# Sums over sample rows as two 64-row matmuls, and a ring of five banks

## The diff under test

The sums over sample rows of a tile are two matmuls instead of one: rows 0 to 63 with the 160 columns of samples 0 to 3, and rows 64 to 127 with those of samples 4 to 7. The blocks of `xbd` that are left out hold zeros. Each writes a bank of its own, and ScalarE's copy reads both in one instruction. Transposes and dense layers use the first of the two banks. The additional bank is taken from the ring, which has five now, and at the end of the kernel the second half of the second hidden layer goes to the second sums bank.

```diff
--- before.py
+++ after.py
@@ -39,7 +39,9 @@
 NQ = (NF + FQ - 1) // FQ
 ACT_Q = [0, 2, 4, 5, 7, 9]
 DVE_Q = [1, 3, 6, 8]
-NR = 6
+NR = 5
+
+PARTS = 2
 NSLOT = sum(min(FQ, NF - FQ * q) for q in ACT_Q)
 HID1, HID2 = 512, 256
 ND = 16
@@ -136,7 +138,8 @@
 
         ring = ps("ring", [P, NR, 512])
         cur0_ps = ps("cur0_ps", [P, 512])
-        aux = ps("aux", [P, 512])
+        sums = ps("sums", [P, PARTS, 512])
+        aux = sums[:, 0, :]
 
         w1hi = sb("w1hi", [P, NF * H], F32R)
         w1lo = sb("w1lo", [P, NF * H], F32R)
@@ -221,6 +224,10 @@
 
         def bank(t, q):
             return ring[:, (t * NQ + q) % NR, :]
+
+        def tail_h2(n):
+
+            return (ring[:, HID1 // P, 0:P], sums[:, 1, 0:P])[n]
 
         def col(t):
 
@@ -398,8 +405,9 @@
 
             def s_out(t):
                 act.wait_ge(aux_mm, AUX["S", t] + 1)
-                nc.scalar.activation(s_sb[:, t // (TG * GT) % 2, :, col(t):col(t) + TB],
-                                     aux[:, 0:F1 * TB].rearrange("p (b f) -> p f b", b=TB), ACT.Copy).then_inc(aux_out, 1)
+                nc.scalar.activation(s_sb[:, t // (TG * GT) % 2, :, col(t):col(t) + TB].rearrange("p f (h b) -> p f h b", h=PARTS),
+                                     sums[:, :, 0:F1 * TB // PARTS].rearrange("p h (b f) -> p f h b", b=TB // PARTS),
+                                     ACT.Copy).then_inc(aux_out, 1)
 
             def z2_out(turn):
                 act.wait_ge(aux_mm, AUX["L2", turn] + 1)
@@ -478,7 +486,7 @@
                 act.wait_ge(tail_h1_mm, n + 1)
                 nc.scalar.activation(h1t[:, n, :], ring[:, n, 0:P], ACT.Relu, bias=b1_sb[:, n:n + 1]).then_inc(tail_h1_act, 1)
             act.wait_ge(tail_h1_mm, HID1 // P + 1)
-            nc.scalar.activation(h2t[:, 0, :], ring[:, HID1 // P, 0:P], ACT.Relu, bias=b2_sb[:, 0:1]).then_inc(tail_h1_act, 1)
+            nc.scalar.activation(h2t[:, 0, :], tail_h2(0), ACT.Relu, bias=b2_sb[:, 0:1]).then_inc(tail_h1_act, 1)
             act.wait_ge(tail_mm, 2)
             nc.scalar.activation(y_sb[:, (NTURN - 1) * P:B], cur0_ps[0:1, 0:P], ACT.Copy).then_inc(tail_out, 1)
 
@@ -595,7 +603,7 @@
                 dve.wait_ge(tail_h1_mm, n + 1)
                 relu(h1t[:, n, :], ring[:, n, 0:P], b1_sb[:, n:n + 1], tail_h1_dve)
             dve.wait_ge(tail_h1_mm, HID1 // P + 2)
-            relu(h2t[:, 1, :], ring[:, HID1 // P + 1, 0:P], b2_sb[:, 1:2], tail_h1_dve)
+            relu(h2t[:, 1, :], tail_h2(1), b2_sb[:, 1:2], tail_h1_dve)
 
         @block.tensor
         def _(pe):
@@ -674,8 +682,11 @@
                     pe.wait_ge(last_sum, 2)
                 g, n = divmod(t, GT)
                 pe.wait_ge(xbd_in[g % 2], (g // 2 + 1) * TB * 16)
-                nc.tensor.matmul(aux[:, 0:F1 * TB], cur1[:, t % 2, :], xbd[:, g % 2, n, :, :].rearrange("p b f -> p (b f)"),
-                                 start=True, stop=True).then_inc(aux_mm, 1)
+                for h in range(PARTS):
+                    rows, some = slice(h * P // PARTS, (h + 1) * P // PARTS), slice(h * TB // PARTS, (h + 1) * TB // PARTS)
+                    ins = nc.tensor.matmul(sums[:, h, 0:F1 * TB // PARTS], cur1[rows, t % 2, :],
+                                           xbd[rows, g % 2, n, some, :].rearrange("p b f -> p (b f)"), start=True, stop=True)
+                ins.then_inc(aux_mm, 1)
 
             def layer2(turn):
                 pe.wait_ge(aux_out, AUX["L2", turn] if turn < NTURN - 1 else AUX["S", NT - 1] + 1)
@@ -777,7 +788,7 @@
             for k in range(HID1 // P):
                 pe.wait_ge((tail_h1_act, tail_h1_dve)[k % 2], k // 2 + 1)
                 for m in range(HID2 // P):
-                    ins = hidden2(ring[:, HID1 // P + m, 0:P], m, (k,))
+                    ins = hidden2(tail_h2(m), m, (k,))
                     if k == HID1 // P - 1:
                         ins.then_inc(tail_h1_mm, 1)
             pe.wait_ge(tail_h1_act, HID1 // P // 2 + 1)
```

## What the kernel has to compute

```python
x0 = xk = e                                    # [512, 39, 16]
for W in (f0, f1, f2):
    z = einsum('bfd,bgd->bfgd', x0, xk).reshape(b, f * g, d)
    cur = einsum('bpd,pm->bmd', z, W)          # [512, 128, 16]
    outs.append(cur)
    xk = cur
z = sum(concatenate(outs, axis=1), axis=-1)    # [512, 384]
h = concatenate([z, dense_ctx], axis=1)
h = maximum(h @ W_top1 + b_top1, 0)
h = maximum(h @ W_top2 + b_top2, 0)
y = h @ W_top3
```

## Where the time went without the edit

| | before |
|---|---|
| median of three runs | 673.8 us (672.1 to 673.96) |
| the profiled execution's own time | 673.57 us |
| its span | 671.8 us |
| TensorE matmul busy | 652.2 us, 97% |
| VectorE busy | 512.8 us, 76% |
| ScalarE busy | 460.8 us, 69% |
| GpSimd busy | 461.5 us, 69% |
| granted TensorE clock | 0.997 |

### One profiled run, no edit

One profiled execution on the slowest core, in us unless ns is written; L12 is line 12 of the kernel. 1 busy time (PEld: TensorE's weight loads), 2 busy tenths in 40 slices (PEclk: granted clock), 3 DMA queues, 4 the chain that ended last, 5 costly groups with the idle time before them and its releaser, 6 DMA issues.

```text
span 671.8 us, 10383 instructions
## 1 busy us (share of the span) xinstructions
PE 652.2 (97%) x2906; PEld 499.1 (74%) x2906; DVE 512.8 (76%) x1330; ACT 460.8 (69%) x1604; POOL 461.5 (69%) x437
## 2 busy tenths in 40 slices
PE   4899999999999999999999999999999999999998
PEld 3576768677797777768688686867779777777877
DVE  4389888889836788888883689888984678888880
ACT  3275869687745777869583595968774577786971
POOL 6788797978754587878783469797865468644540
PEclk9899999999999999999999999999999999999999
DMA  7528824050310321414140040504032032130000
GB/s 188 138 66 236 228 45 138 9 137 11 102 45 3 100 48 48 99 23 124 20 127 7 20 122 8 140 8 137 12 96 52 2 99 49 48 98 0 1 0 1
DMA packets 45967, 47.64 MB, mean 71 GB/s; under 512 B 17686, under 2 KB 30213, under 8 KB 45782
## 3 DMA queue, kind: packets, MB, share of 16 engines
q1 hardware_dynamic: 39279, 43.15, 23.1%
q0 software_dynamic: 5664, 1.38, 2.6%
q10 hardware_dynamic: 967, 2.46, 1.3%
HBM read 40.40 MB, written 5.24 MB: 68 GB/s over the span
## 4 chain that ended last, share of the span: by engine, by line
PE 93%; DMA 3%; SPq 1%; ACT 1%; POOL 1%; DVE 1%; issue 1%; ACTq 0%
PE ring L625 21%; PE ring L626 21%; PE ring L627 21%; PE cur_ps L664 14%; PE aux L683 5%; PE aux L677 5%; PE aux L695 2%; PE aux L643 1%; PE aux L700 1%; DMA eg<-tables,idx 1%; POOL eg L327 1%; PE cur_ps L652 1%; SPq L257 1%; DMA x_by_field<-eg 1%; DMA z<-x_by_field 1%
## 5 line engine op out<-in xcount | busy, mean ns | idle before, releaser
L373 ACT ACTIVATE prod<-ring,xr 128x128 f32<-128x128 f32 x1472 | 413.7, 375 | 128.5 <-PE ring L627 119.1
L522 DVE SCALAR_TENSOR_TENSOR prod<-ring,xr,prod 128x128 f32<-128x128 f32 x1024 | 285.9, 343 | 108.6 <-PE ring L627 87.8
L625 PE MATMUL ring<-w1hi,chi 128*128 128x512 f32 (+1 forms) x640 | 304.5, 476 | 0.9 <-DVE clo L508 0.9
L626 PE MATMUL ring<-w1lo,chi 128*128 128x512 f32 (+1 forms) x640 | 249.6, 390 | 0.0
L627 PE MATMUL ring<-w1hi,clo 128*128 128x512 f32 (+1 forms) x640 | 249.6, 390 | 0.0
L327 POOL DMA_INDIRECT eg<-tables,idx x177 | 191.5, 1082 | 48.9 <-issue 48.1
L625 PEld LDWEIGHTS ring<-w1hi,chi 128*128 128x128 f32 x640 | 120.5, 188 | 49.6 <-issue 22.1
L626 PEld LDWEIGHTS ring<-w1lo,chi 128*128 128x128 f32 x640 | 121.0, 189 | 47.6 <-issue 21.6
L627 PEld LDWEIGHTS ring<-w1hi,clo 128*128 128x128 f32 x640 | 120.3, 188 | 25.9
L336 POOL TENSOR_TENSOR prod<-prod 128x512 f32<-128x512 f32 x64 | 94.5, 1477 | 51.6 <-DVE prod L522 51.5
L339 POOL TENSOR_TENSOR prod<-prod 128x512 f32<-128x512 f32 x64 | 88.2, 1379 | 43.0 <-DVE prod L522 39.2
(11 more groups left out here) (65 smaller groups left out, 238.1 us busy)
## 6 DMA issues: line engine op xcount, KB each, us to landing
z<-x_by_field SPq DMA_DIRECT2D x105, 240.0 KB, 5.2
a<-x_by_field SPq DMA_DIRECT2D x15, 240.0 KB
x_by_field<-eg SPq DMA_DIRECT2D x30, 110.0 KB
eg<-tables,idx POOLq DMA_INDIRECT x177, 2.6
w_sb<-w SPq DMA_DIRECT2D x1, 2496.0 KB, 9.9
xbd<-xr SPq DMA_DIRECT2D x128, 10.0 KB
s_sb<-w ACTq DMA_DIRECT2D x3, 640.0 KB, 10.5
x_by_field<-eg SPq DMA_DIRECT2D x15, 100.0 KB
```

The lines of the kernel that those rows point to most:

```text
L373: ins = nc.scalar.activation(prod[:, t % 2, FQ * k + i, :], bank(t, q)[:, i * H:(i + 1) * H], ACT.Copy, scale=xr[:, g % 2, n, f:f + 1])
L522: ins = nc.vector.scalar_tensor_tensor(out=v, in0=bank(t, q)[:, i * H:(i + 1) * H], scalar=xr[:, g % 2, n, f:f + 1], in1=v, op0=ALU.mult, ...
L625: nc.tensor.matmul(o, chi[:, g % 2, c], w1hi[:, w], start=True, stop=False)
L626: nc.tensor.matmul(o, chi[:, g % 2, c], w1lo[:, w], start=False, stop=False)
```

## Forecast, written ahead of the run

TensorE was taken to bound the kernel: from 673.8 us, 8.5 us saved at the sums, less 1 to 2 us for exposed weight loads and 0 to 1 us for ring stalls, gave 667.5 us, range 660 to 683.

## On the chip

The edit cost 0.85% of the run time.

The kernel got slower: 678.92 us (median of four runs, 677.86 to 679.79) against 673.34 us for the kernel before (four runs, 672.1 to 673.96). The ratio is 1.0085, 95% interval 1.0063 to 1.0106, so 5.6 us more. The profiled execution took 677.86 us, with a span of 676.0 us and a granted TensorE clock of 1.0. Runs of one kernel lie about 2 us apart by whether their granted clock was 1.0 or just under it, so a median moves a little with the mix.

The account below looks back on a forecast made before the run.

Parts of the forecast that it names:

- TensorE's stream is the kernel's time: Whole kernel: the chain of waits runs 93% over TensorE, so whatever its stream gains or loses changes the time.
- the sums cost 0.54 us a tile before: Sums over sample rows, old kernel: one 320-column float32 matmul recorded as two instructions, 0.27 us each, 0.54 us the pair.
- 0.14 us for each shortened instruction: Sums after the change: four instructions of 160 columns, about 0.14 us each, 0.55 us if they follow one another.
- three steps of four: Sums' two halves: second instruction of the first runs beside first of the second; three steps, 0.41 us; taken as likeliest.
- The term of the saving: Sums on TensorE: partly overlapping halves save 0.13 us for each of 64 tiles, 8.5 us in all.
- exposed weight loads: TensorE at the sums: weight loads not hidden behind matmuls, charged 1 to 2 us over the whole kernel.
- case on the other side: Sums: switching to 64 rows and back costs 0.15 us each way, 0.71 us a tile, 685 us; slower overall given 0.33.
- the sum behind 667.5 us: Whole kernel: from 673.8 us, 8.5 us saved at the sums, less 1 to 2 us weight loads and 0 to 1 us stalls.
- the shorter ring: Product banks cut to five: second bank comes free about half a microsecond before TensorE wants it; stalls 0 to 1 us in all.

## Afterwards

### Why the prediction was wrong

The main cause: the two 64-row matmuls do run side by side and halve the stream of a tile's sums from 0.54 to 0.27 us, but going from the 128-row products to them and back costs a fixed 0.41 us per tile. So the sums cost 0.68 us instead of 0.54. Over the tiles TensorE, which sets the end, lost 7.1 us at the sums and got 1.6 us back elsewhere, and the kernel went from 673.3 to 678.9 us.

- That TensorE's stream is the kernel's time was right. The chain runs 94% over it after the change, and what was added at the sums arrived in the total, less 1.6 us elsewhere, 1.1 of them waits for layer 0's inputs that closed.
- That the sums cost 0.54 us a tile before was right, and so was 0.14 us for each shortened instruction: with the same split but all 128 rows in both matmuls, the sums took 0.55 us and the kernel 672.8 us, ratio 1.001 (0.9992 to 1.0028) to the kernel before. Hence neither the number of instructions, nor the second bank, nor ScalarE's copy from two banks is the cost.
- That the halves would overlap in three steps of four was too cautious. They overlap fully: with 320 instead of 160 columns in each 64-row matmul a tile's sums grew by 0.26 us, two steps of 0.13; and with one of the two matmuls left out, the distance across the sums was 1.25 us against 1.26, and the kernel took 677.9 us. The term of the saving was mis-sized, 0.13 us forecast and 0.27 us real.
- The step that failed is the price of reaching that overlap. The forecast charged 1 to 2 us in the whole kernel for exposed weight loads and nothing for the array running empty; it kept the way from 128 rows to 64 and back for its case on the other side, at 0.15 us each way, a price with no row behind it. The runs show that it is no side case. It is paid in each tile, about 0.2 us each way, and in single records of the kernel after it comes apart: ahead of the sums 0.09 us without stream and 0.11 us of a weight load that hides behind nothing (from a half's first instruction to its second it is 0.24 us, where 160 columns take 0.135), and the same two ahead of the next product, 0.40 us together (0.41 from the rounded costs). The exposed loads alone come to about 13 us over the 62 crossings (an estimate, 62 x 0.21), not 1 to 2.
- That this price goes by visits, and not by instructions, is shown by moving one of the two matmuls ahead of the tile's last product, so that the same four instructions need two visits: their cost rose from 0.68 to 1.32 us a tile, 0.27 of it for the lost overlap and the rest for the second visit, and the kernel took 719.7 us.
- The case on the other side had the mechanism right, the array running empty and a weight load that isn't hidden. Its 0.71 us a tile came close to the measured 0.68 partly by luck: it took 0.41 us for the sums' stream where 0.27 was measured, and 0.30 us for the way there and back where it was 0.41. The measured time lies inside the range only because the range was drawn towards this case (685 us by its own sum); the sum behind 667.5 us doesn't lead there.
- The Trainium skill, page TensorEngine Tiling (Array Packing), section Key Properties, says that changing the tiling mode, not just the tile, drains TensorE. The traces agree, with 0.09 us without stream at each change. They show beside it that the weight load stays behind the change: before, the sums' load started together with the last product matmul; after, it started 0.27 us later, with the sums themselves, and the next product's load waited likewise. What the array does in the 0.09 us the rows don't tell.
- That the shorter ring costs 0 to 1 us was right: with the ring of five banks and the old sums the kernel took 673.3 us, ratio 1.0001 (0.9986 to 1.0015) to the kernel before, with products 0.702 us apart as before.

### What to carry to other kernels

Dividing the array for a small matmul pays only if one visit saves more than the visit costs. A visit is one stretch of 64-row matmuls between 128-row ones. Here the two halves saved 0.27 us of stream and the visit cost 0.41 us, so by these numbers about 0.82 us of 128-row matmuls would have to be halved in one visit to break even, for example by putting several tiles' sums together (an estimate; this wasn't run). Count a weight load at each end of the visit at its full time, since it hid behind nothing here, and judge such a change by the distances between starts on the bounding engine, since busy time can fall while the time rises.

### What the runs showed of the hardware that was not expected

- The second of two 64-row float32 matmuls was almost free, 0.01 us, although each is recorded as two instructions. The Trainium skill, page TensorE: Matmul & The Clock Gate, Part 3 (Packing small matmuls), says that row tiles run concurrently a few nanoseconds apart. These traces agree for float32 with two halves, which start 7 ns apart.
- The way in and the way back cost the same, about 0.2 us each: 0.09 us without stream and 0.11 us of a weight load that isn't hidden. With one 64-row matmul left out, or with 320 columns in each, both parts stayed as they were.
- Where TensorE stood idle anyway, the division did win. At the end of the kernel, it waits for the last sums and then for their copy. There the time from the start of the sums to layer 2, which needs the copy, fell from 1.31 to 1.07 us. Two rows of the timeline before, and two after:

```profile
654.84 0.78 PE L677 MATMUL aux<-xbd,cur 128*128 128x320 f32 x2 [0.62 <-issue]
...
656.15 0.38 PE L683 MATMUL aux<-s_sb,w_sb 128*128 128x128 f32 x1 [0.53 <-ACT s_sb L401]
```

```profile
659.34 0.54 PE L687 MATMUL sums<-xbd,cur 64*128 64x160 f32 x4 [0.62 <-issue]
...
660.41 0.38 PE L694 MATMUL sums<-s_sb,w_sb 128*128 128x128 f32 x1 [0.53 <-ACT s_sb L408]
```

The copy could start 0.24 us sooner (0.58 us behind the start of the sums instead of 0.82), and no product stood in line.
